# A vision transformer with joint attention and experts: left image halves on VectorE, identity products on TensorE, and a new order of work

## What was changed

VectorE makes the left halves of all images. TensorE runs 26 matmuls of the identity with itself ahead of the first embedding, 8 ahead of the first scores, 5 ahead of the first transposes of item 0 and 6 ahead of its projection. The two parts of image 0 are loaded ahead of the convolution weights. The order of the steps on every engine is a new one over the whole kernel; the diff shows the head of each list, and what follows there are moves of single steps by a few places.

```diff
     def left_halves(n):
-        act.wait_ge(loaded[n], 48)
-        act.wait_ge(gap_zero, 2)
+        dve.wait_ge(loaded[n], 48)
+        dve.wait_ge(gap_zero, 2)
         if n >= ROWED:
-            act.wait_ge(embedded, 2 * (n - ROWED) + 2)
+            dve.wait_ge(embedded, 2 * (n - ROWED) + 2)
         for c in range(2):
-            act.activation(by_column(n % ROWED, 0, c), patch_columns(n, c, 0), ACT.Copy).then_inc(left_copied, 1)
+            dve.tensor_copy(by_column(n % ROWED, 0, c), patch_columns(n, c, 0)).then_inc(left_copied, 1)
...
+    def stay_active(count):
+        for k in range(count):
+            pe.matmul(C.bank[2][:, 0:D], C.ident[:, :], C.ident[:, :], start=True, stop=True)
+
+    def wake_up():
+        pe.wait_ge(set_up, IDENT_READY)
+        stay_active(26)
...
     def scores_for_max(i, u):
+        if i == 0 and u == 0:
+            M.stay_active(8)
...
     def turn_first(i):
+        if i == 0:
+            M.stay_active(5)
...
     def project_in(i):
+        if i == 0:
+            M.stay_active(6)
...
             def _(sp):
+                M.load_first_image(0)
+                M.load_first_image(1)
                 M.load_convolution(1)
                 M.load_convolution(0)
-                M.load_first_image(0)
-                M.load_first_image(1)
                 M.load_image(1)
                 load_first_qkv(sp, C, A)
                 M.load_image(2)
+                load_row_biases(sp, C, A)
                 M.load_image(3)
                 L.stack_high(0)
                 L.stack_low(0)
-                load_row_biases(sp, C, A)
...
             def _(dve):
+                M.zero_keys(0)
                 M.zero_gap(0)
-                M.zero_keys(0)
                 M.zero_gap(1)
+                M.first_left_halves()
                 M.walk_tokens()
-                M.first_left_halves()
                 M.position_and_cls()
+                M.zero_keys(1)
+                M.add_position(0)
+                M.left_halves(1)
+                L.first_statistics(0)
+                M.first_turned_weights()
+                M.copy_small()
+                L.first_norm(0)
                 M.tree_matrices()
-                M.add_position(0)
-                L.first_statistics(0)
-                M.copy_small()
-                M.first_turned_weights()
-                M.zero_keys(1)
-                L.first_norm(0)
-                M.zero_keys(2)
-                M.copy_known(0)
+                M.left_halves(2)
                 M.add_position(1)
                 L.first_statistics(1)
-                M.copy_known(1)
+                M.copy_known(0)
                 L.low_parts(0)
                 L.first_norm(1)
+                M.copy_known(1)
                 M.powers_of_p()
-                L.low_parts(1)
+                M.left_halves(3)
...
             def _(act):
                 act.preload_act_table_set("natural_log_exp_and_others")
                 M.load_tokens()
+                M.load_small()
                 M.load_positions()
-                M.load_small()
                 M.right_halves(0)
+                M.query_key_biases_by_side()
                 M.store_cls()
-                M.query_key_biases_by_side()
                 M.right_halves(1)
-                M.left_halves(1)
                 L.first_scaled(0)
+                M.right_halves(2)
+                L.high_parts(0)
                 M.copy_squares(0)
-                L.high_parts(0)
-                M.left_halves(2)
-                M.right_halves(2)
                 M.copy_squares(1)
                 L.first_scaled(1)
                 L.high_parts(1)
                 M.copy_squares(2)
                 M.right_halves(3)
-                M.left_halves(3)
...
             def _(pe):
-                M.spread_tokens()
+                M.wake_up()
                 M.embed(0, 0)
                 M.embed(0, 1)
+                M.spread_tokens()
                 M.turn_small()
-                M.tree_round(0)
                 M.embed(1, 0)
                 L.turn_first(0)
+                M.embed(1, 1)
                 L.project_in(0)
-                M.embed(1, 1)
+                M.tree_round(0)
+                M.embed(2, 0)
                 M.tree_round(1)
-                M.embed(2, 0)
                 L.turn_first(1)
+                M.embed(2, 1)
+                L.project_in(1)
                 M.tree_round(2)
-                L.project_in(1)
-                M.embed(2, 1)
                 L.scores_for_max(0, 0)
                 L.scores_for_max(0, 1)
+                M.tree_round(3)
                 L.project_values(0)
                 L.scores_for_max(0, 2)
                 L.scores_for_max(0, 3)
-                M.tree_round(3)
+                M.embed(3, 0)
                 L.scores_for_max(0, 4)
                 L.scores_for_max(0, 5)
-                M.embed(3, 0)
+                M.tree_round(4)
                 L.scores_for_max(0, 6)
                 L.scores_for_max(0, 7)
-                M.embed(3, 1)
                 L.scores_for_max(1, 0)
                 L.turn_maxima(0)
-                M.tree_round(4)
                 L.scores_for_max(1, 1)
-                L.scores_for_max(1, 2)
+                M.embed(3, 1)
```

More of the change, by code:

```diff
@@ L1615, in _ @@
                 L.stack_low(15)
-                for u in range(0, 3):
+                for u in range(0, 4):
                     X.spread_shares(u)
-                X.store(0)
-                X.spread_shares(3)
-                for u in range(1, 4):
+                for u in range(0, 4):
                     X.store(u)
@@ L1767, in _ @@
-                L.maximum(0, 6)
                 L.values_with_bias(0)
-                L.maximum(0, 7)
+                for u in range(3, 8):
+                    L.maximum(0, u)
+                L.maximum(1, 0)
+                M.copy_known(4)
                 L.first_norm(2)
-                L.maximum(1, 0)
+                L.maximum(1, 1)
+                M.zero_keys(2)
+                M.copy_known(5)
+                for u in range(2, 5):
+                    L.maximum(1, u)
                 M.add_position(3)
-                L.maximum(1, 1)
@@ L1774, in _ @@
-                L.maximum(1, 2)
-                M.copy_known(4)
-                L.maximum(1, 3)
+                L.maximum(1, 5)
                 L.values_with_bias(1)
[L1778 to L1781, removed]
                 L.first_statistics(3)
+                L.maximum(1, 6)
+                L.maximum(1, 7)
                 L.low_parts(2)
@@ L1804, in _ @@
                 L.second_norm(1)
-                L.maximum(3, 4)
                 L.low_parts(4)
-                M.text_rows()
-                for u in range(5, 8):
+                for u in range(4, 8):
                     L.maximum(3, u)
@@ L1847, in _ @@
                 L.low_parts(7)
-                for u in range(3, 6):
+                L.maximum(6, 3)
+                L.values_with_bias(6)
+                for u in range(4, 8):
                     L.maximum(6, u)
-                L.values_with_bias(6)
-                L.maximum(6, 6)
-                L.maximum(6, 7)
                 L.mlp_residual(4)
@@ L2204, in _ @@
                 L.first_scaled(4)
-                L.exponential(2, 3)
-                L.exponential(2, 4)
+                for u in range(3, 7):
+                    L.exponential(2, u)
                 L.high_parts(4)
-                for u in range(5, 8):
-                    L.exponential(2, u)
+                L.exponential(2, 7)
                 L.second_scaled(1)
@@ L2235, in _ @@
                 L.high_parts(6)
-                for u in range(4, 8):
+                for u in range(4, 7):
                     L.exponential(4, u)
                 L.second_scaled(3)
+                L.exponential(4, 7)
                 L.gelu_table(3)
@@ L2261, in _ @@
                 L.first_scaled(8)
-                for u in range(2, 5):
-                    L.exponential(6, u)
+                L.exponential(6, 2)
+                L.exponential(6, 3)
                 L.high_parts(8)
-                for u in range(5, 8):
+                for u in range(4, 8):
                     L.exponential(6, u)
@@ L2335, in _ @@
                 L.one_over_denominators(10)
-                for u in range(0, 3):
+                for u in range(0, 4):
                     L.exponential(11, u)
                 L.first_scaled(13)
-                L.exponential(11, 3)
                 L.exponential(11, 4)
@@ L2364, in _ @@
                 L.one_over_denominators(12)
-                L.exponential(13, 0)
-                L.exponential(13, 1)
+                for u in range(0, 3):
+                    L.exponential(13, u)
                 L.first_scaled(15)
-                L.exponential(13, 2)
                 L.exponential(13, 3)
+                L.exponential(13, 4)
                 L.high_parts(15)
-                L.exponential(13, 4)
-                L.exponential(13, 5)
```

(132 more changed lines are left out.)

671 lines of the change are left out of this document (320 added, 351 removed).

## The computation

```python
tok = patches(x) @ conv_w + conv_b                 # 196 patches of 16 x 16 x 3 -> 128
h = concat([cls, tok], axis=1) + pos_embed         # 197 x 128 for each image
for i in range(4):                                 # depth
    y = layernorm(h, ln1_w[i], ln1_b[i])
    q, k, v = split(y @ qkv_w[i] + qkv_b[i])       # 8 heads of 16
    h = h + (softmax(q @ k.T * scale) @ v) @ proj_w[i] + proj_b[i]
    y = gelu(layernorm(h, ln2_w[i], ln2_b[i]) @ fc1_w[i] + fc1_b[i])
    h = h + (y @ fc2_w[i] + fc2_b[i])
h = layernorm(h, norm_w, norm_b)
h = concat([h, tree_encoding(x_txt) * powers_of_p], axis=1)     # 77 more rows
h = h + linear_attention_and_mlp(layernorm(h))
h = h + top_two_of_eight_experts(layernorm(h))
```

## Baseline

| | |
|---|---|
| time, median of 3 (lowest to highest) | 368.29 us (367.5 to 368.6) |
| the profiled execution's own time | 368.52 us |
| its span on the slowest core (6) | 366.7 us |
| spans of the eight cores | 360.0 to 366.7 us |
| TensorE matmul busy (PE) | 322.4 us, 88% |
| TensorE weight load busy (PEld) | 259.5 us, 71% |
| VectorE busy (DVE) | 273.8 us, 75% |
| ScalarE busy (ACT) | 233.4 us, 64% |
| GpSimd busy (POOL) | 110.3 us, 30% |
| mean granted TensorE clock of the cores | 0.959 to 0.984 |

### Its profile

How to read it: one execution, slowest core, us unless ns; L and a number is a source line. 1 busy time by engine, 2 the same in 40 slices (tenths; PEclk the granted TensorE clock), 3 DMA queues, 4 the chain that set the end, 5 groups by cost and what they waited for, 6 DMA issues and landing times.

```text
span 366.7 us, 8104 instructions; the slowest of 8 cores (360.0 to 366.7 us)
## 1 busy us (share of the span) xinstructions
PE 322.4 (88%) x2879; PEld 259.5 (71%) x2879; DVE 273.8 (75%) x938; ACT 233.4 (64%) x438; POOL 110.3 (30%) x198
## 2 busy tenths in 40 slices
PE   0857989999999989988989998988879999999995
PEld 0846886766677667766776676766667889998994
DVE  7474647787787758768878786778693799989993
ACT  1748737878888898887887884864524334534431
POOL 4061000334323121355344521365660305010000
PEclk9996869999999999999999998999996999999998
DMA  6961374234414531112111220000000403051300
GB/s 125 135 85 50 103 168 136 79 111 120 108 63 144 136 95 48 55 34 70 46 50 41 69 63 7 3 2 1 2 0 1 125 1 124 2 140 35 105 16 17
DMA packets 31244, 24.88 MB, mean 68 GB/s; under 512 B 6103, under 2 KB 29885, under 8 KB 30691
## 3 DMA queue, kind: packets, MB, share of 16 engines
q1 hardware_dynamic: 30731, 24.18, 25.5%
q10 hardware_dynamic: 472, 0.17, 0.3%
HBM read 14.01 MB, written 0.60 MB: 40 GB/s over the span
## 4 chain that ended last, share of the span: by engine, by line
PE 35%; issue 27%; POOL 18%; DVE 15%; ACT 2%; SPq 1%; DMA 1%; POOLq 0%; DVEq 0%; ACTq 0%
PE bank L1484 6%; PE bank L1493 5%; PE bank L367 5%; POOL prep_ew_lo L602 3%; POOL att_rm L579 3%; POOL h L586 2%; POOL h L594 2%; PE bank L827 2%; POOL att_rs L569 2%; PE bank L1244 2%; PE bank L1237 2%; DVE att_xn L633 1%; DVE tail_ew L1088 1%; PE bank L810 1%; PE bank L848 1%
## 5 line engine op out<-in xcount | busy, mean ns | idle before, releaser
L611 DVE TENSOR_REDUCE att_negm<-bank 99x2 f32<-99x394 f32 x128 | 68.2, 560 | 19.4 <-PE bank L810 18.9
L717 ACT ACTIVATE att_E<-bank 99x396 f32<-99x396 f32 (+1 forms) x128 | 58.8, 499 | 14.7 <-PE bank L798 13.8
L810 PE MATMUL bank<-kst,qst 96*99 96x396 f32 x128 | 48.3, 407 | 7.4 <-DMA kst<-att_parts 6.5
L798 PE MATMUL bank<-qst,kst 104*99 104x198 f32 (+1 forms) x256 | 45.4, 280 | 1.3 <-ACT qst L777 0.3
L798 PEld LDWEIGHTS bank<-qst,kst 104*99 104x99 f32 (+1 forms) x256 | 34.6, 168 | 9.2 <-ACT qst L777 3.4
L810 PEld LDWEIGHTS bank<-kst,qst 96*99 96x99 f32 x128 | 20.6, 168 | 16.9 <-DMA kst<-att_parts 8.6
L566 POOL TENSOR_TENSOR att_ve<-att_mv,eps 99x2 f32<-99x2 f32 x16 | 4.4, 273 | 91.0 <-DVE att_mv L625 91.0
L827 PE MATMUL bank<-att_E,vblk 98*32 98x198 f32 (+1 forms) x512 | 28.3, 338 | 0.2 <-ACT att_E L717 0.2
L827 PE MATMUL bank<-att_E,oblk 98*32 98x198 f32 (+1 forms) x512 | 27.9, 335 | 0.0
L367 PE MATMUL bank<-emb_w,emb_rowed 112*98 112x128 f32 x128 | 23.3, 361 | 3.3 <-issue 1.9
L1445 ACT ACTIVATE tail_mid_hi<-layers_fc 128x548 fp32r<-128x548 f32 x21 | 13.8, 659 | 18.4 <-DVE layers_fc L1397 11.1
(11 more groups left out here) (219 smaller groups left out, 827.9 us busy)
## 6 DMA issues: line engine op xcount, KB each, us to landing
qst<-att_parts SPq DMA_DIRECT2D x48, 99.0 KB, 2.6
kst<-att_parts SPq DMA_DIRECT2D x96, 49.5 KB, 2.3
tail_spread<-weights_dram SPq DMA_DIRECT2D x4, 1096.0 KB, 5.8
emb_img<-in_x_dram SPq DMA_DIRECT2D x9, 196.0 KB, 5.4
tail_ew<-in_L_ffn_w_dram SPq DMA_DIRECT2D x1, 1024.0 KB
tail_ew<-in_L_ffn_w_dram SPq DMA_DIRECT2D x2, 512.0 KB
emb_img<-in_x_dram SPq DMA_DIRECT2D x6, 98.0 KB, 5.3
layers_w_qkv<-in_L_tok_qkv_w_dram SPq DMA_DIRECT2D x1, 576.0 KB
```

Of the source, the lines that this page charges most:

```text
L611: dve.tensor_reduce(negm[p][:, c_, g::PAIRS], src, AX.X, ALU.max, negate=True).then_inc(maxed, 1)
L717: act.activation(E[c_][0:nk, g, :, :], score_bank[u % 2][0:nk, 0:2 * NTP].rearrange("p (j t) -> p j t", j=2), ACT.Exp, scale=HD ** -0.5).t ...
L798: mm = pe.matmul(score_bank[u % 2][0:nk, j * NTP:(j + 1) * NTP], kst[q4][0:GUARD + HEADS, j, g, c_ * CP:c_ * CP + nk], qst[q4][0:GUARD + H ...
L810: pe.matmul(max_bank[u % 2][0:CP, 0:2 * NTP], qst[q4][0:GUARD, g, c_ * CP:(c_ + 1) * CP], kst[q4][0:GUARD, :, g, :], start=True, stop=True ...
```

## Expected

TensorE was taken to bound the kernel, busy 322.4 of 366.7 us. The terms -2.0 - 1.5 - 1.5 - 0.5 + 2.0 + 1.0 - 0.5 gave -3.0 us, so 365.3 us, between 361.0 and 370.5.

## Timing with the edit

Faster: a run takes 1.1% less time than it did.

| | before | after |
|---|---|---|
| time, median (lowest to highest) | 367.89 us (366.88 to 368.6), 4 runs | 363.89 us (362.69 to 364.11), 4 runs |
| ratio, 95% interval | | 0.9887 (0.9853 to 0.9920) |
| the profiled execution's own time | 368.52 us | 364.11 us |
| its span on the slowest core | 366.7 us (core 6) | 362.3 us (core 4) |
| spans of the eight cores | 360.0 to 366.7 us | 353.6 to 362.3 us |

The change made the kernel 4.0 us faster. The page of the kernel after has this line of busy times; it answers to the earlier trace rows. TensorE runs 90 instructions more, the identity products; on this core they took 14.0 us, and everything else took 10 us less than before.

A forecast was written before the change was run, and what follows sets the result against it.

The forecast's parts named there:

- Left halves on VectorE: Image embedding at the start: six left-half copies leave ScalarE for VectorE, winning 2.0 us for image 2, 1.5 for image 3.
- First embedding: Image 0's embedding at the start: no longer behind the token spreading, but its weights load last; 0.5 us won.
- Identity products: Start: 26 fill the wait for data (5.2 us); 1.5 us won at the clock, 2.0 us spent on the other 19.
- The clock part of the step: First 40 us: 3.5 us lost to the lowered clock; identity products may keep part of it, 1.5 us won.
- Image 1's left pair ahead of item 0's statistics: VectorE at the start: image 1's left pair (1.6 us) now stands before item 0's statistics; 1.0 us lost.
- The order behind the prologue only shifts waits: Everything behind the start: the new order only shifts waits between engines; 0.5 us won.
- The way to the other side: Item 0's projection stands later, scores start 3 to 4 us later, clock falls anyway: 371 us; slower given chance 0.25.

## Looking back

### Why the prediction was right in its time, and where its reasons were wrong

The forecast was 365.3 us, 3.0 us less than before; measured were 363.9 us, and 361.5 us in a repetition. Its reason held for the image copies. It missed the main cause: the new order behind the start, which it had put down as 0.5 us. That the total came out near is luck.

**The main cause.** The new order of the last part (from item 13 on: the last items, the joint attention and the experts) is worth 6.0 us: put into the old kernel alone, it brought 367.9 down to 361.8 us (3.6 to 7.6 us by the interval). From the hidden layer of item 15 to the end, every kernel with this order took 106 us by the median of the cores, and both with the old one 110 us. Most of these 4 us go with the clock: 3.4 and 4.3 us were lost at it between 240 and 300 us with the old order, and nothing with the new one. The rest of the 6 us lies ahead of item 15: from item 12 to it the old order took 38.4 and 39.7 us, the new one 35.2 to 36.7 us. On the slowest core of the old kernel TensorE waited 1.6 us for a norm of VectorE, was busy only 2.90 us between 270 and 275 us, and then had a granted clock of 0.50 for the next 5 us; with the new order it was busy 3.83 us there and the clock stayed at 1.00.

The new start brings 1.6 us by itself (2.9 us by the ratio) and 4.1 us on top of the new end (361.8 to 357.7 us). The whole new kernel does not keep this: it takes 363.9 and 361.5 us. It gives back 3.8 to 6.2 us in the middle, items 4 to 13, but only where the new order of the middle meets the 19 identity products behind the first embedding. With the old order in the middle and all products it takes 357.7 us, and with the new order there and without the 19 products 358.5 us. Items 3 to 12 took 114.2 to 118.7 us in the profiles of the three kernels that have both, and 107.1 to 110.5 us in all others. How the two work together is not shown, nor which of the moved steps does it in each part.

**Left halves on VectorE: forecast 3.5 us (2.0 and 1.5), measured 2.9 us.** With these copies back on ScalarE the kernel took 364.4 against 361.5 us. The mechanism was the one named, ScalarE's serial copies that TensorE waits for. The place was another: the forecast had put the waits at images 2 and 3, and in the undone kernel it was image 1 that showed the longest, 3.31 us. VectorE took 1.55 us for a pair, ScalarE 2.95 us. The Trainium skill, "VectorE: DVE Perf Modes", section "The perf-mode tier table", lists a copy of fp32 between SBUF tensors at twice the basic rate, 2048 elements in 1227 ns. These copies did not reach it: VectorE took 811 ns for 784 elements, 1.03 ns an element against the 0.60 ns of that row.

**First embedding: forecast 0.5 us, measured 2.9 us earlier.** This term was mis-sized. On the two profiled slowest cores it ended at 17.03 us instead of 19.92 us (by the medians of the cores 16.7 instead of 19.1 us), and most of that is speed: 3.73 us instead of 6.42 us for the same 32 instructions. The forecast counted the old 6.42 us as the normal pace, beside a granted clock given as 1.00. With TensorE kept busy up to 11.4 us the same matmuls ran 1.7 times as fast; without any identity product they took 5.25 to 6.70 us on the eight cores. The Trainium skill, "TensorE: Matmul & The Clock Gate", section "What's actually happening", says that "the default state is throttled, and activity releases the throttle"; the durations agree with it.

**Identity products: forecast 1.5 us won at the clock and 2.0 us spent; no gain in the time was found.** The clock part of the step held where it was forecast: from 0 to 60 us the loss at the clock fell from 6.8 to 3.0 us, averaged over the cores. But the kernel without all 45 products took 359.5 us and the one with only the first 26 took 358.5 us, against 363.9 and 361.5 us with all of them. The products were also larger than forecast: each is two instructions, so that the 26 took 8.84 us instead of 5.2 us, and the 19 took 5.1 us (1.28, 1.85 and 2.02 us) instead of 3.8 us. The first 26 lie in a wait and save some 2 us of the first embedding, and with it of item 0's transposes, but 358.5 us with them and 359.5 us without are not told apart by their intervals. The 19 later ones cost time in this kernel, though how much is open: 5.4 us between intervals that do not overlap (0.971 to 0.983, and 0.985 to 0.992), and 3.0 us against the repetition, where they do (0.976 to 0.986). Taken together, the eight executions with them had a median of 363.3 us and the nine without them 358.6 us. From 60 to 240 us, 7.8 and 4.1 us were lost at the clock with all products, and 1.2 us (the first 26 only) and 2.5 us (none) without the later ones. That the fall is only moved from the start to there is not shown, since the kernel with the copies back on ScalarE has all the products and lost 2.2 us there.

**Image 1's left pair ahead of item 0's statistics: forecast 1.0 us lost.** The pair stands there for 1.55 us (17.52 to 19.07 us), and delays the statistics by some 1.5 us, more than was forecast. It was not tried by itself.

**"The order behind the prologue only shifts waits": forecast 0.5 us won.** This is the step that failed. The shifted waits changed the length of each part, and the granted clock behind them changed too. The end is worth 6.0 us; the middle, together with the later identity products, loses 3.8 to 6.2 us. They nearly cancel, which is why the total came out near. Of the start's lead, 7.1 us at item 3, nothing was left at item 15 in one profiled execution and 4.2 us in another.

**The way to the other side** (scores later by 3 to 4 us, 371 us) did not come: on the profiled slowest cores item 0's projection did start 1.1 us later, at 29.86 us, but the first scores stood at 39.82 instead of 42.37 us.

### What to carry to other kernels

Before a new order is called a shift of waits, look in each stage for the stretch in which TensorE is least busy, and at the granted clock behind it: here the clock fell to half during a run of waits of 0.5 to 0.9 us each. When an order is new from end to end, splice old and new at two cuts and time the combinations: here the end won 6 us and the start 4 us on top of it, where the whole showed 4 to 6 us. Then take out the other parts of the change one by one as well: the loss that the splice puts down to the middle went away just as much when 19 identity products were left out. Work that only keeps TensorE active belongs into a wait that is there anyway, and has to be timed with and without.

### What the runs showed of the hardware

- A granted clock given as 1.00 ahead of the first fall does not mean full speed: 32 matmul instructions took 6.42 us after an idle start (with only the small token products ahead) and 3.73 us after 8.84 us of identity products, both beside 1.00.
- The clock fell to 0.50 without one long wait before it: TensorE was busy 3.62 of 5 us, with waits of 0.54 and 0.42 us, and the fall came as a third, of 0.87 us, began. The two levels are 2.4 GHz and 1.2 GHz.
- The pace behind the identity products did not hold on every core: the 32 matmul instructions took 3.73 us on six cores and 5.40 us on the two where TensorE had waited 2.28 and 2.39 us in between. In the repetition it was 5.40 us behind waits of 1.82 and 2.02 us, and 3.73 us behind one of 1.95 us.
- Falls differ from core to core in the same program. Two timings of the unchanged kernel gave ratios of 0.9887 and 0.9809, and in the profiled execution of the first the slowest core stood 8.7 us behind the fastest (362.3 and 353.6 us). As the slowest core is the metric, differences of 2 to 3 us between orders need repeated timings.
- VectorE took 3.71 us for two scalings of 99 x 128 while GpSimd filled the stacks beside it (both kernels, from 23.70 and from 21.12 us), and 0.59 us for the same two when GpSimd was idle. These scalings stand in front of item 0's transposes in both kernels; no run tried to change it.
